# A vision layer with routed experts: the low parts of the tokens ahead of the result adds and the variance

### What is the reference?

```python
def ffn(x, Wg, bg, W1, b1, W2, b2):          # x: layernorm(h)
    _, idx = top_k(x @ Wg + bg, 2)
    mask = one_hot(idx, 8).sum(axis=-2)
    h = gelu(einsum('td,edh->teh', x, W1) + b1)      # E = 8 experts, D = 64, H = 128
    y = einsum('teh,ehd->ted', h, W2) + b2
    return einsum('ted,te->td', y, mask)
h = h + ffn(layernorm(h), ...)
```

### What does the change do?

In VectorE's `group`, `split_tokens` with its wait moves from the end of the group to ahead of `result` and `variance2`. Nothing else is touched; the other engines' lists stay as they were.

```diff
                 if norm:
                     centre(u + 3, 1 - p)
+                if prep:
+                    dve.wait_ge(up_ps, 4 * u + 4)
+                    split_tokens(u + 2, p)
                 if done:
                     result(u - 1, 1 - p)
                 if norm:
                     variance2(u + 3, 1 - p)
-                if prep:
-                    dve.wait_ge(up_ps, 4 * u + 4)
-                    split_tokens(u + 2, p)
```

### What does the profiler show before the change?

How to read it: one execution, slowest core, us unless ns; L and a number is a source line. 1 busy time by engine, 2 the same in 40 slices (tenths; PEclk the granted TensorE clock), 3 DMA queues, 4 the chain that set the end, 5 groups by cost and what they waited for, 6 DMA issues and landing times.

```text
span 269.9 us, 4981 instructions
## 1 busy us (share of the span) xinstructions
PE 238.2 (88%) x1544; PEld 165.4 (61%) x1544; DVE 180.5 (67%) x539; ACT 141.2 (52%) x263; POOL 82.2 (30%) x98
## 2 busy tenths in 40 slices
PE   5387799999999868699999999999999999999993
PEld 5376689999998857445545545455455455464641
DVE  2677279999997577766676676676676776656222
ACT  1060154467854723556845845845745755655540
POOL 8113536556762550333033033033023023110000
PEclk9689799999999997999999999999999999999998
DMA  7982011110153000000000000000000000000101
GB/s 153 232 160 87 7 39 43 39 39 6 39 194 158 2 0 4 1 0 19 2 21 19 0 19 19 0 19 19 0 19 19 3 17 19 16 3 19 23 0 38
DMA packets 18959, 10.25 MB, mean 38 GB/s; under 512 B 11950, under 2 KB 17710, under 8 KB 18816
## 3 DMA queue, kind: packets, MB, share of 16 engines
q1 hardware_dynamic: 16704, 8.88, 13.0%
q10 hardware_dynamic: 2112, 1.05, 1.9%
q0 software_dynamic: 128, 0.13, 0.3%
HBM read 5.86 MB, written 4.19 MB: 37 GB/s over the span
## 4 chain that ended last, share of the span: by engine, by line
PE 52%; DVE 24%; issue 8%; POOL 6%; ACT 5%; DMA 3%; DVEq 1%; POOLq 0%
PE ps L998 14%; PE ps L990 12%; PE ps L991 11%; PE ps L975 3%; DMA w_rows<-in_L_attn_Wv_dram 3%; PE ps L1010 3%; POOL xc L328 2%; DVE s2b L717 2%; PE ps L818 2%; DVE xhl L725 2%; DVE osum L762 2%; DVE s L580 2%; DVE kdiag L616 2%; ACT x_sb L411 2%; DVE qmax L592 2%
## 5 line engine op out<-in xcount | busy, mean ns | idle before, releaser
L502 ACT ACTIVATE pt<-ps 128x1024 f32<-128x1024 f32 x64 | 64.2, 1024 | 43.6 <-PE ps L991 42.9
L998 PE MATMUL ps<-pt,w_sb 128*64 128x512 f32 x256 | 61.8, 604 | 0.0
L990 PE MATMUL ps<-xhl,w_hh 128*128 128x512 f32 x128 | 53.8, 420 | 0.0
L991 PE MATMUL ps<-xm,w_aug 82*128 82x512 f32 x128 | 51.0, 398 | 0.0
L363 POOL TENSOR_TENSOR rstd<-var,minus_half 128x4 f32<-128x4 f32 x16 | 16.1, 1008 | 109.1 <-DVE var L718 109.1
L998 PEld LDWEIGHTS ps<-pt,w_sb 128*64 128x64 f32 x256 | 15.6, 136 | 28.3 <-issue 23.5
L990 PEld LDWEIGHTS ps<-xhl,w_hh 128*128 128x128 f32 x128 | 25.2, 197 | 6.2 <-ACT pt L502 0.8
L492 ACT ACTIVATE xm<-ps 18x128 fp32r<-18x128 f32 x64 | 17.1, 268 | 20.5 <-PE ps L981 19.9
L991 PEld LDWEIGHTS ps<-xm,w_aug 82*128 82x128 f32 x128 | 24.3, 190 | 4.6
L869 PE MATMUL ps<-w_bd,x_pt 128*128 128x128 f32 x192 | 26.6, 285 | 0.0
L869 PEld LDWEIGHTS ps<-w_bd,x_pt 128*128 128x128 f32 x192 | 26.1, 201 | 0.7
(11 more groups left out here) (112 smaller groups left out, 395.9 us busy)
## 6 DMA issues: line engine op xcount, KB each, us to landing
residual_by_patch<-h_sb SPq DMA_DIRECT2D x8, 256.0 KB, 2.0
h<-residual_by_patch SPq DMA_DIRECT2D x1, 2048.0 KB, 7.8
out_dram<-xc SPq DMA_DIRECT2D x16, 128.0 KB, 2.0
x_sb<-in_x_dram ACTq DMA_DIRECT2D x4, 256.0 KB, 6.8
x_sb<-in_x_dram SPq DMA_DIRECT2D x4, 256.0 KB, 8.4
w_raw<-in_L_ffn_W_dram SPq DMA_DIRECT2D x2, 256.0 KB
posb<-in_L_tok_pos_embed_dram SPq DMA_DIRECT2D x1, 256.0 KB, 9.4
aug_raw<-in_L_ffn_W_dram SPq DMA_DIRECT2D x1, 256.0 KB
```

The costliest lines, as they stand in the source:

```text
L502: nc.scalar.activation(hid[:, pair], ps[:, at:at + 2, :], ACT.Gelu).then_inc(hid_ready, 1)
L990: nc.tensor.matmul(ps[:, bank, :], w1_hh[:, e, :], xhl[p][:], start=True, stop=False)
L991: mm = nc.tensor.matmul(ps[:, bank, :], w_aug[:, e * HID:(e + 1) * HID], xm[p][:], start=False, stop=True)
L998: mm = nc.tensor.matmul(ps[k * E:(k + 1) * E, B_DOWN, :], w2_sb[:, 2 * pair + k, :], hid[:, pair, k, :], start=False, stop=(pair == 3), sk ...
```

### What were the times without the change?

| | before |
|---|---|
| device time, median (us) | 271.4 |
| profiled execution: its time / span (us) | 271.68 / 269.9 |
| TensorE busy (matmul) | 238.2 us, 88% |
| VectorE / ScalarE / GpSimd busy | 180.5 / 141.2 / 82.2 us |
| 180 to 200 us: TensorE / VectorE / ScalarE busy | 18.88 / 13.89 / 12.20 us of 20 |
| granted TensorE clock, 120 to 255 us | 1.00 |
| TensorE idle before the gate matmuls (L975), ended mostly by `xhl` of L725 | 9.2 us, 7.9 of it |
| group at 180 to 190 us: mask written until (L751) / its weight load | 190.32 / 190.76 us |

### What happened to the run time?

New time over old: 0.9882, so faster.

The changed kernel takes 271.24 us (median of 20 runs, 268.0 to 272.48); the kernel before, timed beside it, 273.44 us (20 runs, 271.15 to 275.0). The ratio is 0.9882, with a 95% interval of 0.9844 to 0.9921: faster, but by less than 2%. The forecast was 7.4 us less, 264.0 us. The launches of each kernel fall into two clusters, with medians of 271.3 and 273.9 us before and 269.0 and 272.0 us after, and the ratio, which leaves out the slowest five of the changed kernel, comes out a little above the 1.9 to 2.3 us between like clusters.

The account below looks back on a forecast made before the run. TensorE was taken to set the pace, idle regularly only until VectorE's low parts are written. 271.4 us less 7.6 (12 groups x 0.63), with a few hundredths per group given back to later routing, gave 264.0 us; range 262.8 to 266.4 us.

Parts of the forecast that it names:

- the start of the sum: Whole kernel: the 271.4 us before the change, from which the forecast took 7.6 us.
- VectorE's low parts end the idle time before the gate: Feed-forward loop: TensorE's only regular idle stretch ends when VectorE writes the low parts; moved, they end near 184.85, not 186.29.
- A group without that wait takes 9.33 us, so 12 groups give 7.6 us: Steady groups: 9.96 us falls to group 13's 9.33 us, 0.63 less; 12 groups gain, 7.6 us.
- The mask was 0.44 us ahead of its need and should stay in time: Routing before the mask transpose: starts near 186.45, 0.05 to 0.1 us after the gate's earlier end; 0.44 us slack suffices.
- The strongest way to the other side: Variance beside routing delays it over 0.44 + 0.63 us per group; 0.1 us lost in each of 12 gives 272.6 us.
- The variance comes about 1 us later and that harms nothing: VectorE's variance in each group: about 1 us later, but its tokens are transposed a group later.

### Why was the prediction wrong?

The change made the kernel 1.2% faster (ratio 0.9882, 0.9844 to 0.9921; 2.2 us between the medians, 273.44 and 271.24) where 7.4 us, 2.7%, was forecast. **The main cause of the small gain:** moving the low parts ahead moved VectorE's routing against GpSimd's work. GpSimd's multiply of the normalised tokens and its copy of the high parts, 0.61 us each, now run in the middle of routing and hold VectorE's small operations with two SBUF operands, which last 0.5 to 0.6 us instead of 0.19. The mask then comes late, and TensorE idles before the mask's transpose instead of before the gate. From the gate in group 1 to the gate in group 14, 13 groups, the kernel took 128.79 us before and 126.61 us after; with only GpSimd's two operations cut to a few columns it took 121.66 us. So the change gave 2.2 us there, and the holding took 126.61 - 121.66 = 4.95 us, including what late starts of routing cost once the holding has used up the slack. TensorE's idle time before the mask's transpose says the same: from 116 to 250 us it is 0.0 us before, 4.9 us after, and 0.4 us after with GpSimd's two operations cut. The forecast time was low by 7.2 us. 4.95 us of that is the holding; most of the rest is the start of the sum, 271.4 us from three launches where 20 launches gave 273.44 us.

Point by point:

- *VectorE's low parts end the idle time before the gate.* Right. They now end 0.89 us ahead of the gate, and TensorE's idle time before it fell from 9.2 to 2.4 us.
- *A group without that wait takes 9.33 us, so 12 groups give 7.6 us.* The size was right for a kernel in which nothing else moves: with the variance put ahead of the low parts the 13 groups took 121.10 us, 9.32 us each and 7.7 us less than before.
- *The mask was 0.44 us ahead of its need and should stay in time, since routing starts only 0.05 to 0.1 us after the gate's end.* This is the step that failed. It took routing's 3.32 us as fixed. In the group at 184 us routing began on time, 0.65 us after the gate's start, but took 188.97 - 184.95 = 4.02 us instead of 3.32; the 0.70 us more, less the 0.44 us of slack, leave 0.26 us, and TensorE waited 0.27 us. In the next group (gate at 193.92) the step failed in its other half too: routing began 1.08 us after the gate's start, 0.43 us later than before the change, its operations were held for 0.49 us in all, and TensorE waited 0.49 us.
- *The strongest way to the other side was routing held back by the variance and ScalarE.* The variance was indeed the link, but through GpSimd, which waits for it. Queue order alone cost little: with GpSimd's work cut and VectorE's list as changed, routing began late in five of the 13 groups, for instance 1.07 us after the gate's start (192.41 against 191.34), and the next gate still came 9.34 us later (200.68), because the slack of 0.44 us took it in. In one group, where routing began 1.37 us after the gate's start, TensorE waited 0.26 us. The 13 groups took 0.56 us more than with the variance first (121.66 against 121.10), which is about what queue order can have cost by itself. On top of the holding it costs more: after the change TensorE waited 0.45 us or more in the groups with a late start and 0.23 to 0.27 us in the others.
- *The variance comes about 1 us later and that harms nothing.* It did come about 1 us later in the group, and routing came some 0.6 us earlier; together that moved GpSimd's multiply from 0.39 us ahead of routing to 1.25 us behind its start, which the prediction did not follow up. With VectorE's list untouched and GpSimd's multiply made to wait until the mask was written, the 13 groups took 121.50 us.

Could it have been read beforehand? Yes. In the kernel before, two operations of the start-up routing were held, and the timeline of both engines shows by whom:

```profile
109.38 0.61 POOL L368 TENSOR_TENSOR xn<-xc,rstd 128x256 f32<-128x256 f32 x1
109.94 0.60 POOL L376 CAST xm<-xhl 64x512 fp32r<-64x512 f32 x1
```

```profile
109.59 0.45 DVE L738 TENSOR_TENSOR pick<-hit,best 128x32 f32<-128x32 f32 x1
110.07 0.51 DVE L747 SCALAR_TENSOR_TENSOR score<-pick,score 128x32 f32<-128x32 f32 x1
```

They are the lines, and nearly the durations (0.45 and 0.51 against 0.56 and 0.52), that then appeared in the steady groups. The Trainium skill states the rule ("SBUF — State Buffer", section "Who interferes with whom"): a VectorE instruction with two SBUF inputs contends with a GpSimd instruction that reads SBUF. In its section "SBUF: two separate sides" it adds that whichever starts first gets the shared pair of ports and the other fully blocks. By that rule, the traces agree for the multiply and the copy: the held routing operations end 0.04 to 0.06 us after GpSimd's, while reductions, and operations with one operand from PSUM, kept their 0.19 us beside the same two. They agree on who comes first, too. With the multiply made to wait for the mask, VectorE's 256-column add took 0.87 us instead of 0.42 where the copy had started 0.02 us ahead of it, and GpSimd's copy took 0.85 us instead of 0.61 where the add had started 0.04 us ahead.

### What carries over to other kernels?

When an operation is moved in one engine's list, draw the new times of every engine that waits for what was moved or pushed back, and look at what those will overlap: here GpSimd's 1.2 us after the variance mattered more than VectorE's own order. Before counting on slack, ask whether the work inside it keeps its duration; compare the shortest and longest duration of one instruction in the trace of before, and find what ran beside the long one. If a wait is taken away, put what feeds GpSimd early enough that it is done before VectorE's short chain of two-operand work (here the variance first, 121.10 us for 13 groups against 126.61).

### What was not expected of the hardware?

- GpSimd's power operation (L363) is recorded for 1.01 us from 185.04 on, over two VectorE operations with two SBUF operands (L734 at 185.62, L735 at 185.85), and both took 0.19 us. The Trainium skill ("SBUF — State Buffer", section "SBUF: two separate sides") says that whichever of the two starts first gets the shared pair of ports for the whole instruction; for this operation on 4 columns, as it is recorded, the trace does not agree. In these groups only the wide multiply and copy held anything: cut to 4 columns of each token, the multiply (183.91, 0.22 us) left the pick beside it (L738 at 184.01) at 0.19 us. Spans on GpSimd are rough, so which part of it holds the pair stays open.
- VectorE started routing late in every second group of the loop after the change, for instance by 0.43 us at 195.00, though the gate's matmuls had ended at 194.53 and the variance at 194.57. It recurs once per pass of the loop of two groups, at the first routing after the jump back to the loop's start. Whether the jump costs it was not tested. It is no fixed time: with the variance first, VectorE ended its list at 193.50 and began such a routing 0.19 us later, at 193.69.
- The granted clock fell to the lower level, 1.2 GHz, for some microseconds ahead of the third group in some executions and not in others. The same two windows of the kernel before and of the second profile of the changed kernel (the clock stands third from the end):

```profile
110.00:112.00 2.00, 0.00 (x0) 0.00 (x0) 1.73 (x9) 0.83 (x1) 0.54 (x1) 1.00 0.01 4
112.00:114.00 2.00, 1.80 (x8) 1.50 (x9) 1.32 (x4) 1.37 (x5) 0.00 (x0) 1.00 0.00 0
```

```profile
110.00:112.00 2.00, 0.00 (x0) 0.00 (x0) 1.75 (x8) 0.89 (x1) 0.60 (x2) 0.90 0.01 4
112.00:114.00 2.00, 1.74 (x5) 1.45 (x6) 1.36 (x4) 1.07 (x4) 0.00 (x0) 0.50 0.00 0
```

  From the second gate weight load to the third the kernel before took 9.47 us, the changed one 11.01 and 12.27 us in its two profiles. VectorE's list up to where the clock fell is the same in both kernels, and TensorE had been idle alike, so these profiles give no ground to charge the fall to the change; whether the change alters how often it happens was not tested.
